# Decoder layer: the middle stage by sequence, feed-forward tiles between cross scores, four small banks, maxima split by other engines

## What was changed

- Order: the first sequence's self output is transposed, projected, normed and turned into cross queries ahead of the second's. The second's follows while other work of the group runs.
- Feed-forward: hidden tiles 2 to 7 all run between the cross scores (two quarter-tiles behind each of the first 12), and the output in the last 4. Before, tiles 2 to 5 and half of 6 ran in the middle stage, the rest behind the first 6 cross scores, and the output behind scores 8 to 15.
- Banks: `small` gets the two `o_ps` banks as banks 2 and 3, used in the middle stage alone.
- Maxima: the cut of the negated maxima into three bf16 parts moves from VectorE (`cut_max`) to ScalarE (two casts) and GpSimd (two subtractions).
- Cross keys: the first and second bf16 part move from VectorE to ScalarE, by half. The copies of xnT3 and xnT1 out of PSUM move from VectorE to ScalarE too.
- Statistics buffers are one per norm, and statistics of the next input are taken during the cross attention.

```diff
-    return (["k2_0"] + p("m2T_1", "o2t0", "o2t1", "o2t2", "o2t3")
...
+    attention = (["k2_0"] + p("m2T_1", "o2t0", "o2t1", "o2t2", "o2t3")
+                 + ["v2_0", "k2_1", "m1T_0"] + p("oT2_0", "oT2_1") + p("out2_0", "out2_1")
+                 + ["v2_1", "m1T_1", "o1t0", "o1t1", "oT1_0", "o1t2"])
+    middle = (["out1_0"] + p("xnT3_0", "xnT3_1") + ["o1t3"] + n("xnT1_0", "xnT1_1") + p("h0") + ["oT1_1"]
+              + n("qa") + ["xnT2_0", "out1_1", "q2_0"] + n("q0", "q1") + n("k", "v_0", "v_1")
+              + ["xnT2_1"] + p("h1") + ["q2_1"])
+    scores = p("h2", "h3", "h4", "h5", "h6", "h7") + ["m2T_0"] + p("ffn0", "ffn1")
+    return over(2, attention) + over(4, middle, 1) + over(2, scores, 1)
...
+        small = [stack.enter_context(nc.psum_tensor(f"small{n}", [128, 512], f32)) for n in range(2)] + o_ps
...
 @block.gpsimd
+            def cut_rest(a, g, b):
+                blocks, at = slice(NBLK // GB * b, NBLK // GB * (b + 1)), NEG_STEPS * (GB * g + b)
+                pool.wait_ge(neg_step[a], at + 1)
+                G.tensor_tensor(negrest[:, blocks, :], negmax[:, blocks, :], negparts[a][:, blocks, 0:HEADS],
+                                ALU.subtract).then_inc(neg_step[a], 1)
...
 @block.scalar
+            def cut_first(a, g, b):
+                last = N1 // GB * (b + 1) - 1 if a == 0 else N2 // GB * (b + 1) - 1
+                for t in (last, last - 1):
+                    n, before = tile(("S1", "S2")[a], g, t)
+                    act.wait_ge(score_free[n], before + 1)
+                blocks = slice(NBLK // GB * b, NBLK // GB * (b + 1))
+                A.activation(negparts[a][:, blocks, 0:HEADS], negmax[:, blocks, :], ACT.Copy).then_inc(neg_step[a], 1)
...
 @block.vector (body)
                 residual(st, "out1", 0, x2, x1b)
                 residual_done(st, "out1", 0)
-                block_stats(x2, range(2))
+                norm_stats(1, x2, GB * i, range(0, 2), range(0, 2))
+                normalise(st, 0, 3, i)
+                norm_apply(1, x2, GB * i, range(0, 2))
                 residual(st, "out1", 1, x2, x1b)
                 residual_done(st, "out1", 1)
-                norm_stats(1, x2, i, range(2, NBLK))
-                norm_apply(1, x2, i)
-                for b in range(GB):
-                    query2_rest(st, i, b)
-                for b in range(GB):
-                    query2_third(i, b)
+                norm_stats(1, x2, GB * i + 1, range(2, 4), range(2, 4))
+                query2_rest(st, i, 0)
+                norm_apply(1, x2, GB * i + 1, range(2, 4))
+                query2_third(i, 0)
+                query2_rest(st, i, 1)
                 for t in range(N2):
                     row_max(1, i, t)
-                    if t == N2 // 2 - 1:
-                        cut_max(1, i, t, 0)
-                cut_max(1, i, N2 - 1, 1)
+                    if t == 0:
+                        query2_third(i, 1)
...
 @block.tensor (body, cross scores)
                     cross_scores(i, [t])
-                    if prev and t < 6:
-                        hidden_part(st, HT - 2 + (t + 2) // 4, (t + 2) % 4)
-                    elif prev and FFN_FROM <= t < FFN_FROM + 8:
-                        if t == FFN_FROM:
+                    if prev and t < 12:
+                        for n in (2 * t, 2 * t + 1):
+                            hidden_part(st, 2 + n // 4, n % 4)
+                    elif prev:
+                        if t == 12:
                             pe.wait_ge(small_free[st.bank(f"h{HT - 1}")], st.this(f"h{HT - 1}"))
-                        ffn_out(st, (t - FFN_FROM) // 4, [(t - FFN_FROM) % 4])
-                    if t == N2 // 2 + 2:
+                        ffn_out(st, (t - 12) // 2, [2 * (t % 2), 2 * (t % 2) + 1])
+                    if t == N2 // 2 + 3:
                         turn_max(st, 1, i, 0)
```

More of the change, by code:

```diff
@@ new lines, in body_users, with over @@
+    middle = (["out1_0"] + p("xnT3_0", "xnT3_1") + ["o1t3"] + n("xnT1_0", "xnT1_1") + p("h0") + ["oT1_1"]
[3 more added lines that the diff above has]
+    return over(2, attention) + over(4, middle, 1) + over(2, scores, 1)
+def over(banks, names, first=0):
+    return [(name, (first + n) % banks) for n, name in enumerate(names)]
@@ new lines, with __init__ @@
+END_USERS = over(2, ["m2T_1", "o2t0", "o2t1", "o2t2", "oT2_0", "o2t3", "out2_0", "oT2_1", "out2_1", "xnT3_0",
+                     "xnT3_1"] + [f"h{t}" for t in range(HT)] + ["ffn0", "ffn1"])
+class Step:
+    def __init__(self, users, first, i=0, per_iteration=(0,) * 4):
+        self.place, seen = {}, list(first)
+        for name, bank in users:
+            self.place[name] = bank, seen[bank]
+            seen[bank] += 1
+        self.first, self.after, self.i, self.per = first, tuple(seen), i, per_iteration
@@ L76, in bank, with opened @@
     def bank(self, name):
-        return self.place[name] % 2
+        return self.place[name][0]
     def before(self, name):
-        n = self.place[name] // 2
-        return n + self.i * self.half if self.half else n
+        bank, n = self.place[name]
+        return n + self.i * self.per[bank] if self.per[bank] else n
     def this(self, name):
         return self.before(name) + 1
+    def opened(self, bank):
+        return self.first[bank] + self.i * self.per[bank] if self.per[bank] else self.first[bank]
@@ L89, in steps @@
 def steps():
[L91 to L94, removed]
+    pro = Step(over(2, PROLOGUE), (0,) * 4)
+    first = Step(body_users(False, True), pro.after)
+    once = Step(body_users(True, True), (0,) * 4).after
+    last = Step(body_users(True, False), tuple(n + (NG - 2) * m for n, m in zip(first.after, once)))
     def body(i):
         if isinstance(i, int):
-            return Step(first, len(pro)) if i == 0 else Step(last, b_last)
-        return Step(mid, b1 - len(mid), i, len(mid))
@@ L101, in steps @@
-    return Step(pro, 0), body, Step(END_USERS, b_last + len(last))
+            return first if i == 0 else last
+        return Step(body_users(True, True), tuple(n - m for n, m in zip(first.after, once)), i, once)
+    return pro, body, Step(END_USERS, last.after)
 def positive(value):
@@ L171, in layer @@
         ffn16 = sb("ffn16", [128, NBLK, DM], fp16)
[L172 to L175, removed]
+        stats = [sb(f"stats{n}", [128, NBLK, 6]) for n in range(3)]
+        moments = [sb(f"moments{n}", [128, NBLK, 2]) for n in range(3)]
+        vareps = [sb(f"vareps{n}", [128, NBLK]) for n in range(3)]
+        rstd = [sb(f"rstd{n}", [128, NBLK]) for n in range(3)]
         xn1 = sb("xn1", [128, NBLK, DM])
@@ L361, in body @@
                         put_query2(n, b, i)
+                    if nxt and b == 0:
+                        swap_pairs(st)
                 if nxt:
@@ L490, in body @@
                 st = BODY(i)
+                if prev:
+                    cut_rest(1, i - 1, 1)
+                    cut_third(1, i - 1, 1)
+                cut_rest(0, i, 0)
+                cut_third(0, i, 0)
+                if nxt:
+                    inverse_root(0, i + 1)
+                cut_rest(0, i, 1)
                 for t in range(N1):
@@ L493, in body @@
                         bound(i, t)
-                    if prev and t == 1:
+                    if t == 0:
+                        cut_third(0, i, 1)
+                    if prev and t == 4:
                         inverse_root(2, i - 1)
-                    if nxt and t == 7:
-                        inverse_root(0, i + 1)
-                inverse_root(1, i)
+                for b in range(GB):
+                    inverse_root1(i, b)
                 if nxt:
@@ L536, in keys, with keys_second, turn_batch, cut_second @@
                 act.wait_ge(small_full[bk], st.this(f"k2_{c}"))
-                bank, free = small[bk], small_free[bk]
-                A.activation(k2f[:, c, :], bank[:, :], ACT.Identity, bias=bk2[:, c:c + 1]).then_inc(free, 1)
+                bank = small[bk]
+                A.activation(k2p[:, 0, c, :], bank[:, :], ACT.Identity,
+                             bias=bk2[:, c:c + 1]).then_inc(part1["k2"], 1)
+            def keys_second(st, c):
+                bk = st.bank(f"k2_{c}")
+                act.wait_ge(small_free[bk], st.this(f"k2_{c}"))
+                A.activation(k2p[:, 1, c, :], k2f[:, c, :], ACT.Copy).then_inc(part2["k2"], 1)
+            def turn_batch(st, name, b, out):
+                bk = st.bank(name)
+                act.wait_ge(small_full[bk], st.this(name))
+                bank, free = small[bk], small_free[bk]
+                A.activation(out[:, :, SEQ * b:SEQ * b + SEQ], bank[:, :].rearrange("p (c q) -> p c q", c=NC),
+                             ACT.Copy).then_inc(free, 1)
+            def cut_first(a, g, b):
[5 more added lines that the diff above has]
+                A.activation(negparts[a][:, blocks, 0:HEADS], negmax[:, blocks, :], ACT.Copy).then_inc(neg_step[a], 1)
+            def cut_second(a, g, b):
```

(118 more changed lines are left out.)

161 lines of the change are left out of this document (71 added, 90 removed).

## The program it belongs to

```python
x = x + attn(layernorm(x))             # 16 heads of 16, 4 key/value heads, latent q (64) and kv (32), rope, causal
x = x + xattn(layernorm(x), ctx, mask) # 16 heads of 16; keys and values from ctx; out @ wo.T + bo
x = x + ffn(layernorm(x))
# ffn: h = relu(x @ w1.T + b1), 1024 wide; h and w2 rounded to a 4/3-bit float;
#      out = hq @ wq.T + bq, rounded to a 5/10-bit float
```

## Baseline

| | before |
|---|---|
| median of 3 runs | 1980.95 us |
| profiled execution | 1985.14 us, span 1983.5 us |
| TensorE matmul busy | 1792.5 us (90%) |
| VectorE busy | 1391.6 us (70%) |
| ScalarE busy | 865.7 us (44%) |
| GpSimd busy | 643.4 us (32%) |
| mean granted TensorE clock | 0.98 of full |
| chain that ended last | PE 56%, issue 19%, DVE 12%, POOL 6%, DMA 3%, ACT 2% |

### One profiled run, no edit

One profiled execution on the slowest core, in us unless ns is written; L12 is line 12 of the kernel. 1 busy time (PEld: TensorE's weight loads), 2 busy tenths in 40 slices (PEclk: granted clock), 3 DMA queues, 4 the chain that ended last, 5 costly groups with the idle time before them and its releaser, 6 DMA issues.

```text
span 1983.5 us, 33931 instructions
## 1 busy us (share of the span) xinstructions
PE 1792.5 (90%) x12542; PEld 1036.3 (52%) x12542; DVE 1391.6 (70%) x2192; ACT 865.7 (44%) x1320; POOL 643.4 (32%) x698
## 2 busy tenths in 40 slices
PE   2879999999989999899999989999899999989897
PEld 1545555555545555555555545555555555545554
DVE  4668585785858768585885858768585786858662
ACT  3325344443444335344443544345344543544343
POOL 3241414324151251414324151252415324151300
PEclk9979999999999999999999999999999999999998
DMA  6370543725245270543725245270543725154230
GB/s 166 46 104 12 82 62 46 104 32 78 41 65 85 33 105 20 81 62 46 104 33 81 37 67 82 33 113 14 80 60 46 104 33 84 35 70 70 34 44 11
DMA packets 86606, 124.08 MB, mean 63 GB/s; under 512 B 10481, under 2 KB 53938, under 8 KB 86322
## 3 DMA queue, kind: packets, MB, share of 16 engines
q1 hardware_dynamic: 83650, 115.26, 41.5%
q0 software_dynamic: 2160, 7.87, 1.0%
q10 hardware_dynamic: 768, 0.57, 0.1%
HBM read 21.42 MB, written 8.39 MB: 15 GB/s over the span
## 4 chain that ended last, share of the span: by engine, by line
PE 56%; issue 19%; DVE 12%; POOL 6%; DMA 3%; ACT 2%; SPq 0%; POOLq 0%; ACTq 0%; DVEq 0%
PE small L1013 9%; PE o_ps L1174 7%; PE small L1237 6%; DVE negmax L746 5%; PE score L1139 5%; PE score L1096 5%; PE score L1101 4%; POOL P L469 3%; PE score L1066 3%; PE small L1268 3%; DVE xn L732 2%; DMA Q<-negT 2%; PE small L1284 2%; DVE negparts L757 2%; PE small L997 2%
## 5 line engine op out<-in xcount | busy, mean ns | idle before, releaser
L746 DVE TENSOR_REDUCE negmax<-score 128x4 f32<-128x1024 f32 (+1 forms) x448 | 538.8, 1222 | 124.9 <-PE score L1101 83.2
L570 ACT ACTIVATE P<-score 128x1024 f32<-128x1024 f32 x448 | 447.8, 1025 | 178.7 <-PE score L1116 105.1
L1174 PE MATMUL o_ps<-P,V 128*32 128x256 f32 (+1 forms) x4096 | 283.3, 363 | 25.1 <-POOL P L469 19.8
L781 DVE TENSOR_TENSOR P<-P,cross_bound 128x1024 f32<-128x1024 f32 x192 | 226.5, 1221 | 56.7 <-ACT P L570 50.8
L468 POOL TENSOR_TENSOR carrier<-minus_half 128x1 f32<-128x1 f32 x160 | 56.1, 351 | 644.4 <-ACT P L570 640.2
L1013 PE MATMUL small<-xnT,w 128*128 128x512 f32 x392 | 204.7, 665 | 5.2 <-ACT inT L527 2.7
L1096 PE MATMUL score<-K,Q 96*128 96x256 bf16 x1024 | 155.9, 274 | 56.3 <-issue 32.3
L1174 PEld LDWEIGHTS o_ps<-P,V 128*32 128x32 f32 x4096 | 86.4, 108 | 164.6 <-issue 72.8
L1139 PE MATMUL score<-Q,K 99*128 99x256 bf16 x1024 | 155.8, 275 | 7.5 <-DVE negmax L746 7.4
L408 POOL TENSOR_TENSOR rstd<-vareps,minus_half 128x4 f32<-128x4 f32 x48 | 55.0, 1146 | 307.3 <-DVE vareps L727 307.3
L1101 PE MATMUL score<-cross_q,identb 128*128 128x512 bf16 x512 | 154.2, 382 | 0.0
(11 more groups left out here) (141 smaller groups left out, 3034.4 us busy)
## 6 DMA issues: line engine op xcount, KB each, us to landing
Q<-q1p SPq DMA_DIRECT2D x96, 256.0 KB, 7.5
K<-k2p SPq DMA_DIRECT2D x96, 256.0 KB, 8.0
Q<-q2p SPq DMA_DIRECT2D x192, 128.0 KB, 5.0
x_in<-in_x SPq DMA_DIRECT2D x16, 512.0 KB, 7.8
ctxT<-in_ctx SPq DMA_DIRECT2D x16, 512.0 KB, 7.7
k2f<-q1f SPq DMA_DIRECT2D x32, 256.0 KB, 3.5
out_y<-x POOLq DMA_DIRECT2D x15, 512.0 KB, 4.8
K<-k1p SPq DMA_DIRECT2D x96, 64.0 KB, 7.3
```

Source lines behind the costliest of these rows:

```text
L570: A.activation(P[:, t % 4, :], score[b][:, :, :], ACT.Exp, scale=SCALE).then_inc(score_free[b], 1)
L746: V.tensor_reduce(negmax[:, k, h:h + 1024 // w], s.rearrange("p (h w) -> p h w", w=w), AX.X, ALU.max, negate=True).then_inc(score_free[b], 1)
L781: V.tensor_tensor(p, p, cross_bound[:, t % 2, :].unsqueeze(1).broadcast_to([128, 4, SEQ]), ALU.min).then_inc(probs_masked[1], 1)
L1174: last = T.matmul(o_ps[ob][32 * j:32 * j + 32, SEQ * gg + q0:SEQ * gg + SEQ], v, p, start=s == 0, stop=end, tile_position=(0, 32 * j), ski ...
```

## Forecast, written ahead of the run

TensorE, busy 90% of the span, was taken to bound the kernel. Net 9.6 + 1 - 2.6 = 8 us for each of about 15 groups gave 120 us, so 1861 us, 8 times in 10 between 1820 and 1910.

## Measured

New time over old: 0.9758, so faster.

The changed kernel takes 1932.35 us, the median of 4 runs (1924.52 to 1939.73), against 1980.33 us for the kernel before: a ratio of 0.9758, with a 95% interval of 0.9723 to 0.9793. It is faster by 48 us, less than half of the 120 us that were forecast, and it lies above the range.

The account below looks back on a forecast made before the run.

Parts of the forecast that it names:

- moving 4.5 hidden tiles: Middle stage: 4.5 feed-forward tiles leave it, taking 8.1 us of TensorE work away, towards a middle of 27 us.
- the new order saves another 1.5 us in the middle: Middle stage: starting the first sequence's projection, norm and queries early hides 1.5 us of the chain, clock included.
- the norm and the last wait: Middle's serial chain: norm applied to all four blocks, 3.0 us, and 1.65 us with nothing ready before the first cross score.
- the cross scores take 29.5 us against 26.9: Cross scores: hidden tiles 10.9 us, scores 14.3 and output 4.3 make 29.5 us against 26.9, a loss of 2.6.
- VectorE's relief gives 1 us in the self stages: Self stages: a less loaded VectorE gains perhaps 1 us per group.
- the cut of the maxima simply leaves VectorE: Cross scores: the cutting into parts, about 3 us, leaves VectorE, which stops being the limit with maxima at 19.6 us.
- The strongest way to the slower side: Cross stage grows by the full 8.1 us, middle sheds only 4: 4 us lost per group, 2040 us; slower 0.05.

## Afterwards

### Why the prediction was wrong

**The main cause of the measured gain.** It is a shorter middle: per group of two sequences, the stage between self attention and cross scores fell from 39.8 to 26.0 us. Of these 13.8 us, 7.8 are feed-forward work that went elsewhere (4.5 tiles at 1.73 us, twice the 0.86 us that a half tile takes between the changed kernel's cross scores), and the cross scores took that work in for 6.5 us. The other 6 us are saved. TensorE's recorded idle time in the stage fell by 3.4 us (4.9 to 1.5), and its clock stood at the lower level for 2.9 us a group there before and 1.0 us after, which is worth at most 1 us; the rest was not traced to its parts. The two added PSUM banks are needed for all of the gain: with two banks in place of four and all else changed, the kernel took 1995.2 us against 1932.35, no faster than before the change (1980), and 57 of these 63 us lie in the middle stage. The order by sequence was taken out only with the feed-forward tiles back in the middle, and there the kernel took 1946.7 us without it against 1927.1 with it, 20 us. The figures for banks and order come from different kernels, one with the tiles moved and one without, so they do not rank the two parts.

**Why it is half of the forecast.** The forecast's sum was a middle shorter by 9.6 us, cross scores longer by 2.6, self stages shorter by 1: 8 us a group. Measured is a middle 13.8 shorter, cross scores 6.5 longer, self scores 0.8 longer, and 2.9 longer in the second pass of the cross attention, which the forecast did not have: 3.5 us a group.

- *That moving 4.5 hidden tiles shortens the middle by their 8.1 us of TensorE time.* Nearly true of the finished change, where putting the tiles back makes the middle 6.8 us longer; not of the kernel that the forecast read it from. Moved alone in the kernel before, the middle went from 39.8 to 38.7 us and the kernel from 1980 to 2085 us: 7.8 us in which the cross queries are stacked in memory by DMA came to light, and the clock fell, to 0.88 in that stage. With the whole change the second sequence's norm and queries stand over the stacking of the first's, and 1.7 us of waiting are left. And the changed kernel with the tiles put back took 1927.1 us, against 1932.35: the move itself is worth nothing there.
- *That the new order saves another 1.5 us in the middle.* Under-sized: 6 us went. The trace of the kernel before had shown its parts, a wait of 1.4 us for GpSimd's mask, four of 0.2 to 0.5 us for copies out of two banks, a clock of 0.96; the forecast counted the norm and the last wait alone. It had no term for the two added PSUM banks, and with two banks the middle is 4.1 us longer (30.1 us).
- *That the cross scores take 29.5 us against 26.9.* The 29.5 us came out exactly (29.5). The 26.9 was wrong: that stretch ran 4 us into the next stage, and from score to score it had been 23.0 us. TensorE had little room there, and the stage grew by 6.5 us, nearly all of the moved work. This slip and the under-sized gain of the middle cancel (3.9 against 4.2 us). The relief of VectorE, by which the forecast explained the small growth, was worth 0.7 us here: with the cut of the maxima back on VectorE the stage took 30.2 us.
- *That VectorE's relief gives 1 us in the self stages.* The self scores became 0.8 us longer. It is not the split of the maxima, since with that undone it stayed. The trace points to the new cross-key subtraction on VectorE, which stands in order before a row maximum and waits for ScalarE's cast; that is a reading and not shown, as no run changed it by itself. The changed kernel's timeline in the self scores:

```profile
859.19 2.45 DVE L844 TENSOR_REDUCE negmax<-score 128x4 f32<-128x1024 f32 x2
...
861.28 0.69 ACT L580 ACTIVATE k2p<-small,bk 128x512 bf16<-128x512 f32 x1 [1.82 <-PE small L1093]
...
862.00 0.75 DVE L886 SCALAR_TENSOR_TENSOR k2f<-small,bk,k2p 128x512 f32<-128x512 f32 x1 [0.36 <-ACT k2p L580]
...
862.67 3.58 DVE L844 TENSOR_REDUCE negmax<-score 128x4 f32<-128x1024 f32 x3
```

  VectorE loses 1.03 us between two maxima (861.64 to 862.67).
- *That the cut of the maxima simply leaves VectorE.* This is the step that failed, with the one on the self stages. The forecast put nothing for what the cut does on the two engines that take it over. The changed kernel puts GpSimd's subtraction behind a 2.13 us addition and a store, and ScalarE's exponentials behind that. The second pass of the cross attention, for which the sum had no term, grew by 2.9 us a group, part of it a halved clock: from 21.4 to 23.2 us in the six groups at full clock, and to 24.5 to 27.4 in the eight where the clock fell. With the two subtractions put ahead of the addition the kernel took 1893.97 us, with the cut back on VectorE 1899.27. So this wait alone cost 38 us, and the change without it is inside the forecast's range of 1820 to 1910, if on its slow side. With the self stages, 0.8 us lost in place of 1 gained, the two steps make (2.9 + 1.8) us x 14 groups = 66 us, and 1861 + 66 = 1927.

The side of the forecast (faster) was right. The strongest way to the slower side, that the cross stage grows by the full moved work while the middle's chain holds, did not come about here, but it is what happened when the tiles were moved alone: cross scores 8.0 us longer (23.0 to 31.1), middle 1.1 shorter. That the rest of the sum came near (7.3 us net in middle and cross scores, 7.0 forecast) is luck, as two errors of 4 us cancel.

What stays open: how the 5.3 us that the middle lost with both sequences together (39.8 to 34.5) divide among banks, the earlier reciprocal root on GpSimd and the copies moved to ScalarE. Two banks were run only with the order by sequence and the moved tiles, and four banks were never put alone into the kernel before. The order by sequence was taken out only with the tiles in the middle.

### What to carry to other kernels

Work can be taken out of a stage only where nothing else waits under it: look for what the work covers (here 7.8 us of stacking) and give that wait another cover first. When small work is moved from a busy engine to idler ones, read what stands ahead of it in their order and what stands behind it; an operation of 0.26 us held the exponentials for 3 us, and one swap of order gave back 38 us. Where short products alternate over two PSUM banks and a copy (0.6 us) is longer than a product (0.44 us), try more banks early: here four for two were worth 63 us of the changed kernel. A stage's length should be cut at the same instruction before and after, or the sum goes wrong by the overlap.

### What the runs showed of the hardware

- TensorE's clock did not follow its idle time alone. Over the 14 groups it stood at the lower level (1.2 GHz) for 41 us in the kernel before, 51 us in the changed kernel, 31 us with GpSimd's subtractions ahead of its addition, 96 us with two banks and 181 us with the tiles moved alone. In the middle stage of the kernel before TensorE's recorded idle time was 4.9 us a group, and it stood at the lower level for 2.9 us; with two banks it was idle for less, 2.5 us, and stood at the lower level for longer, 3.9. Two banks cost up to (96 - 51) / 2 = 22 of their 57 us in the loop by the clock.
- The clock also fell where no single wait was long: with two banks the longest wait of TensorE in the middle was 0.8 us, and its clock was 0.94 there.

```profile
PE small L1119 <- DVE q2f L910: 0.8, 1, 0.8
PE small L1095 <- ACT hq L665: 0.4, 1, 0.4
PE small L1077 <- DVE x L874: 0.3, 1, 0.3
...
PE small L1346 <- ACT qaT L569: 0.2, 1, 0.2
```

```profile
1152.57:1182.49 29.92, 27.40 (x153) 16.34 (x151) 10.02 (x28) 12.81 (x25) 8.20 (x12) 0.94 0.50 65
```

These are the waits by engine and releaser (total, times, longest), and the window of the same stage.
